# Rows 4 to 2 of the second sweep: the first blocks of the next row moved ahead of the columns

**Profile.** How to read it: one execution, slowest core, us unless ns; L and a number is a source line. 1 busy time by engine, 2 the same in 40 slices (tenths; PEclk the granted TensorE clock), 3 DMA queues, 4 the chain that set the end, 5 groups by cost and what they waited for, 6 DMA issues and landing times.

```text
span 1424.0 us, 12094 instructions
## 1 busy us (share of the span) xinstructions
PE 1402.0 (98%) x4944; PEld 554.7 (39%) x4944; DVE 756.4 (53%) x755; ACT 70.9 (5%) x118; POOL 37.6 (3%) x25
## 2 busy tenths in 40 slices
PE   6999999999999999999999999999999999999998
PEld 3433333433433343444433443434434443333333
DVE  5222533635915657829934663936826924644234
ACT  2200000000000000000001001000000000000000
POOL 2100000000000000000000000000000000000020
PEclk9999999999999999999999999999999999999999
DMA  9999999999979987957956999999999989999998
GB/s 367 420 421 421 421 422 421 422 419 423 421 294 415 396 369 306 421 217 324 383 210 253 421 400 372 388 346 423 356 366 422 397 323 423 421 422 420 400 422 339
DMA packets 77143, 542.07 MB, mean 381 GB/s; under 512 B 9376, under 2 KB 9632, under 8 KB 11552
## 3 DMA queue, kind: packets, MB, share of 16 engines
q1 hardware_dynamic: 76176, 541.10, 93.3%
q10 hardware_dynamic: 912, 0.20, 0.1%
HBM read 539.16 MB, written 2.10 MB: 380 GB/s over the span
## 4 chain that ended last, share of the span: by engine, by line
PE 93%; DMA 6%; DVE 0%; ACT 0%; issue 0%; POOL 0%; POOLq 0%
PE acc L217 60%; PE side L217 28%; DMA ring<-in_adj 6%; PE prod L275 2%; PE turned L269 1%; PE side L299 1%; PE acc L308 0%; PE acc L381 0%; DMA xres<-in_x 0%; PE prod L284 0%; PE side L308 0%; ACT cat L693 0%; POOL rstd L765 0%; DVE centred L498 0%; DVE pre L500 0%
## 5 line engine op out<-in xcount | busy, mean ns | idle before, releaser
L217 PE MATMUL acc<-ring,cat 128*128 128x512 f32 (+1 forms) x2752 | 914.2, 594 | 5.0 <-DMA ring<-in_adj 3.0
L524 DVE SCALAR_TENSOR_TENSOR tally<-ring,tally 128x1024 uint8<-128x1024 f32 x504 | 617.4, 1225 | 107.5 <-DMA ring<-in_adj 75.8
L217 PEld LDWEIGHTS acc<-ring,cat 128*128 128x128 f32 (+1 forms) x2752 | 362.5, 165 | 533.2 <-issue 520.5
L217 PE MATMUL side<-ring,cat 128*64 128x512 f32 (+1 forms) x1696 | 425.1, 595 | 1.1 <-DMA ring<-in_adj 1.1
L217 PEld LDWEIGHTS side<-ring,cat 128*64 128x64 f32 (+1 forms) x1696 | 143.4, 144 | 256.4 <-issue 252.6
L569 DVE TENSOR_TENSOR partial<-partial,side 128x512 f32<-128x512 f32 x34 | 23.4, 687 | 152.9 <-PE side L217 152.9
L521 DVE TENSOR_SCALAR tally<-ring 128x1024 uint8<-128x1024 f32 x8 | 5.6, 694 | 120.2 <-DMA ring<-in_adj 120.1
L765 POOL TENSOR_TENSOR rstd<-var,minus_half 128x8 f32<-128x8 f32 x16 | 26.2, 1638 | 1316.3 <-DVE var L504 1316.3
L547 DVE TENSOR_TENSOR pre<-acc,partial 64x512 f32<-64x512 f32 x14 | 9.7, 690 | 83.5 <-PE acc L217 83.3
L538 DVE TENSOR_TENSOR pre<-acc,partial 64x512 f32<-64x512 f32 x12 | 8.3, 688 | 79.5 <-PE acc L217 79.3
L721 ACT ACTIVATE act_t<-pre 128x512 f32<-128x512 f32 x8 | 5.0, 629 | 533.7 <-DVE pre L538 533.7
(11 more groups left out here) (62 smaller groups left out, 179.9 us busy)
## 6 DMA issues: line engine op xcount, KB each, us to landing
ring<-in_adj SPq DMA_DIRECT2D x512, 1024.0 KB, 13.1
xres<-in_x SPq DMA_DIRECT2D x8, 256.0 KB, 16.0
out<-xres SPq DMA_DIRECT2D x7, 256.0 KB, 17.5
out<-xres SPq DMA_DIRECT2D x2, 128.0 KB, 1.7
w<-in_w ACTq DMA_DIRECT2D x6, 16.0 KB, 8.8
w<-in_w ACTq DMA_DIRECT2D x2, 32.0 KB, 7.8
bias<-in_b ACTq DMA_DIRECT2D x1, 32.0 KB, 12.6
```

The source lines that it names most:

```text
L217: return nc.tensor.matmul(out, weights, ring[:, n % RING, s, half * HALF:(half + 1) * HALF], start=start, stop=False, skip_group_check=True)
L524: nc.vector.scalar_tensor_tensor(out=tally[:, row], in0=tile_in, scalar=0.0, in1=tally[:, row], op0=ALU.not_equal, op1=ALU.add).then_inc(c ...
```

**Starting point.**

| | us |
|---|---|
| median of 3 runs (1425.13 to 1425.81) | 1425.26 |
| the profiled execution: own time | 1425.84 |
| the profiled execution: span | 1424.0 |
| TensorE (PE) busy | 1402.0 (98%) |
| VectorE (DVE) busy | 756.4 (53%) |
| ScalarE (ACT) busy | 70.9 (5%) |

**Computes.**

```python
deg = jnp.maximum((adj != 0).astype(jnp.float32).sum(-1), 1.0) ** (-0.5)
h = jnp.maximum(_layernorm(x), 0.0)
x1 = tanh(concat([adj @ h, h]) @ W0)          # first hop
x2 = tanh(concat([adj @ x1, x1]) @ W1)        # second hop
x = x + x2
h2 = jnp.maximum(_layernorm(x), 0.0)
x = x + relu((h2 - deg * (adj @ h2)) @ W3 + b)
```

**Change tried.** The order of the blocks in the second sweep becomes, by step r (D is a double block, S a column block):

| r | before | after |
|---|---|---|
| 4 | S (5,5) (6,5) (7,5), then D (3,7) (3,6) (3,5) (3,4) | D (3,7) (3,6), S (5,5) (6,5), D (3,5), S (7,5), D (3,4) |
| 3 | S (4,4) to (7,4), then D (2,7) to (2,3) | D (2,7) (2,6), S (4,4) (5,4), D (2,5) (2,4), S (6,4) (7,4), D (2,3) |
| 2 | S (3,3) to (7,3), then D (1,7) to (1,2) | D (1,7) (1,6), S (3,3) (4,3), D (1,5) (1,4), S (5,3) (6,3), D (1,3), S (7,3), D (1,2) |
| 1 | S (2,2) to (5,2), then D and S by turns | the same |

The chain of row r now has its transposes and its product between the loads of the two first double blocks, and VectorE does the chain's work between the counts of those blocks. The core of the diff (the load order follows `step_blocks` too):

```diff
+def step_blocks(r, nb):
+    last = nb - 1
+    double = [(r - 1, col) for col in range(last, r, -1)]
+    single = [(down, r + 1) for down in range(r + 1, nb)]
+    if r == 1:
+        blocks, single = single[:4], single[4:] + [(down, 1) for down in range(1, 5)]
+        while double:
+            blocks += double[:1] + single[:1]
+            double, single = double[1:], single[1:]
+        return blocks + [(0, 1)] + [(down, 1) for down in range(5, nb)]
+    blocks, double = double[:2], double[2:]
+    while single or double:
+        blocks += single[:2] + double[:2]
+        single, double = single[2:], double[2:]
+    return blocks + [(r - 1, r)]
...
 # TensorE
+            for r in range(LAST - 3, 0, -1):
+                pair = acc[(r - 1) % 2]
+                pe.wait_ge(agg3_kept, 2 * (LAST - 1 - r))
+                for i, (row, col) in enumerate(step_blocks(r, NB)):
+                    if i == 0 and r > 1:
+                        stream((1, row, col), both(pair, True), {2: lambda: x2_turn(r), 3: lambda: counts(r)})
+                    elif i == 1 and r > 1:
+                        stream((1, row, col), both(pair), {1: lambda: h2_turn(r), 2: lambda: g2_product(r)})
+                    elif col > row:
+                        if col == r:
+                            g2_kept(r)
+                        stream((1, row, col), both(pair, (row, col) == (0, LAST)))
+                        summed[r - 1] = pairs[0]
...
 # VectorE
-            def count(key):
+            def count(key, some=range(PAIRS)):
                 row = key[1]
-                for c in range(PAIRS):
+                for c in some:
...
+            for r in range(LAST - 3, 0, -1):
+                x2_sum(r)
+                pending = []
+                for i, (row, col) in enumerate(step_blocks(r, NB)):
...
+                    elif i == 0:
+                        count((1, row, col), (0,))
+                        y_and_norm(r)
+                        count((1, row, col), (1,))
+                        norm_last(NB + LAST - r)
+                        count((1, row, col), (2, 3))
+                    elif i == 1:
+                        take_counts(r)
                         count((1, row, col))
+                    elif col > row:
+                        count((1, row, col))
+                        for block in pending:
+                            take_column(*block)
+                        pending = []
...
+                    else:
+                        for block in pending[:-1]:
+                            take_column(*block)
+                        pending = pending[-1:] + [(row, col)]
```

More of the change, by code:

```diff
@@ L68, in load_order @@
     blocks += [(1, last - 1, last - 1), (1, last, last - 1)]
[L69 to L73, removed]
+    blocks += [(1, last - 3, last - 1), (1, last - 3, last - 2)]
+    for r in range(last - 3, 0, -1):
+        blocks += [(1, *block) for block in step_blocks(r, nb)]
     return blocks + [(1, down, 0) for down in range(nb)]
@@ L447, in _ @@
                    {0: lambda: h2_turn(LAST - 2), 1: lambda: g2_product(LAST - 2)})
[L448 to L482, removed]
+            g2_kept(LAST - 2)
@@ new lines, in _ @@
+            stream((1, LAST - 3, LAST - 2), both(one))
+            summed[LAST - 3] = pairs[0]
+            for r in range(LAST - 3, 0, -1):
[12 more added lines that the diff above has]
+                    else:
+                        if (row, col) == (1, 1):
+                            g2_kept(1)
+                        between = {}
+                        if (row, col) == (2, 2):
+                            between = {1: lambda: counts(1), 3: lambda: x2_turn(1)}
+                        if (row, col) == (4, 2):
+                            between = {1: lambda: h2_turn(1), 3: lambda: g2_product(1)}
+                        if (row, col) == (5, 1):
+                            between = {2: lambda: x2_turn(0), 3: lambda: counts(0)}
+                        if (row, col) == (6, 1):
+                            between = {3: lambda: h2_turn(0)}
+                        if (row, col) == (7, 1):
+                            between = {1: lambda: g2_product(0)}
+                        down_column(row, col, between)
@@ L636, in _ @@
             count((1, LAST - 2, LAST - 1))
[L637 to L642, removed]
-                        count((1, row, col))
[L644 to L667, removed]
+            x2_sum(LAST - 2)
@@ new lines, in _ @@
+            y_and_norm(LAST - 2)
+            take_column(LAST - 1, LAST - 1)
+            norm_last(NB + 2)
+            take_counts(LAST - 2)
+            take_column(LAST, LAST - 1)
+            count((1, LAST - 3, LAST - 1))
+            count((1, LAST - 3, LAST - 2))
+            for r in range(LAST - 3, 0, -1):
+                x2_sum(r)
+                pending = []
+                for i, (row, col) in enumerate(step_blocks(r, NB)):
+                    if r == 1 and i == 0:
+                        y_and_norm(1)
+                        take_column(2, 2)
+                        norm_last(NB + LAST - 1)
+                        take_counts(1)
+                    elif r == 1 and i < 4:
+                        take_column(row, col)
+                    elif i == 0:
[6 more added lines that the diff above has]
+                        take_counts(r)
+                        count((1, row, col))
+                    elif col > row:
[3 more added lines that the diff above has]
+                        pending = []
+                    elif (row, col) == (5, 1):
+                        x2_sum(0)
+                        y_and_norm(0)
+                        take_column(5, 1)
+                        norm_last(NB + LAST)
+                        take_counts(0)
+                    elif (row, col) in ((6, 1), (7, 1)):
+                        take_column(row, col)
+                    else:
+                        for block in pending[:-1]:
+                            take_column(*block)
+                        pending = pending[-1:] + [(row, col)]
+                for block in pending:
+                    take_column(*block)
```

**Forecast.** The prediction took TensorE to bound the second sweep, with no matmul added or removed: 1425.3 us plus 1.2 us for 8 further changes between double and column gave 1426.5 us, range 1424.8 to 1428.8.

**Effect.** About level: a run takes 0.16% less time than it did.

The kernel after takes 1423.1 us (median of 15 runs, 1422.23 to 1424.65) against 1425.26 us before (15 runs beside them): ratio 0.9984, 95% interval 0.9977 to 0.9991, so 2.2 us less. The profiled execution took 1423.31 us, its span is 1421.4 us.

A forecast was written before the change was run, and what follows sets the result against it.

The forecast's parts named there:

- TensorE bounds the stretch: Second sweep: TensorE's pieces follow one another without a gap from 850 to 1194 us, where the change acts.
- the pauses of the loads: Same stretch: the loads pause because the ring stands full, so the pauses are not on the path.
- 8 more changes between double and column runs: Rows 4 to 2: 15 changes instead of 7, about 0.15 us each, 1.2 us more.
- a mean block of a run of four, 13.78 us: Double block's time, 55.13 / 4, set against a lone one's 13.93 us to price a change at about 0.15 us.
- VectorE does the chain's work in time with about 2 us to spare: Row's chain: counts taken near 20 us after the row's sum begins, product due at 22, so TensorE is not held up.
- the chain brings as many interruptions as before: Chain in the second sweep: as many interruptions of TensorE as before; the sum adds no time for them.
- The column load of 1.74 us: One load of a column block in the chain of waits, taken as 10.45 / 6 = 1.74 us.
- a faster time needs idle TensorE time that the rows don't show: Whole kernel: a clearly faster time would need unseen idle TensorE time; faster by over 0.2% got chance 0.04.
- the wait for loads at the end, 1.7 us, stays or grows: Very end of the sweep: TensorE's wait for a load stays at 1.7 us or grows by up to a load's part.

**Why the prediction was wrong.**

The main cause of the 2.2 us gained: TensorE changes its tile shape less often, 24 changes at the jobs of three chains fall away and 8 between runs of blocks come in. Column blocks run with tiles of 128*64, double blocks with 128*128, and so do the transposes, the counts and the product of a row's chain. Before, each of these four jobs stood alone among the loads of a column, and TensorE paid at both borders: a transpose took 0.59 us instead of 0.44, and the column's next piece 0.15 us more. The change put them among double blocks of their own shape, where three of the four cost nothing extra. With the chain moved there alone and the blocks in their old order, the kernel took 1421.97 us against 1425.3, and the stretch that the change reorders, from the last product of row 5's chain to the end of block (1,2), 3.29 us less; with the new order alone it took 1426.5 us and 1.39 us more in the stretch. The two add up to what the whole change did there: -3.29 + 1.39 = -1.90, measured -1.89 us.

Point by point:

- That TensorE bounds the stretch and the pauses of the loads are off the path: right. The loads waited 87.7 us for VectorE's counting instead of 23.0, and the kernel became faster.
- That 8 more changes between double and column runs cost 0.15 us each, 1.2 us in all: right in kind, a little small. Into a column run it is 0.15, into a double run 0.20 (the prediction subtracted a mean block of a run of four, 13.78 us, which holds a quarter of one change itself), so 4 x 0.35 = 1.40 us; leaving out the mixing of columns by twos made the stretch 1.40 us shorter.
- That VectorE does the chain's work in time with about 2 us to spare: right, 1.95 us.
- **The step that failed: "the chain brings as many interruptions as before."** Their number is the same, their price isn't: 1.21 us a step among columns, 0.10 among doubles, three steps, 3.3 us that the sum left out. The very term it priced for the blocks, the change between 64- and 128-wide tiles, it did not apply to the jobs of the chain. This was to be read in the trace before: there one product between two double blocks took 0.89 us, and one between columns 1.09. The column load of 1.74 us that the prediction took from a piece behind a transpose (10.45 / 6) holds the price too; without it a load is 1.717.
- That a faster time needs idle TensorE time that the rows don't show: wrong. The lost time stood inside the busy time, in pieces of 3.58 us that should be 3.43. A TensorE without gaps isn't at its floor.
- That the wait for loads at the end, 1.7 us, stays or grows: the 1.7 adds up the waits of a weight load (1.1) and of its matmul (0.6) for the same load, while TensorE stood still 0.60 us. In the two profiled executions this wait went from 0.60 us to none, and the end took 0.64 us less. Other kernels had it or not whatever their order (none with the old order and the counts moved beside the transpose, 0.89 us with the new order and the chain among the columns), so this part isn't settled as an effect of the change. It isn't needed for the sign: of the 2.6 us between the two profiled spans 1.89 lie in the stretch.

**What to carry to other kernels.**

Where TensorE is busy without a gap, divide each piece of the chain by its loads and compare a piece behind an interruption with one in a long run: what is over is the price of the border. Put transposes and small products beside matmuls of their own tile shape, or several of them together in one break, and count a reordering by the changes of shape that it adds and takes away. The two halves of a change can have opposite signs: here the move of the chain was worth 3.3 us and the new order cost 1.4, and only a kernel with each half alone tells that.

**What the runs showed of the hardware.**

- A change of tile shape costs TensorE 0.15 us from 128*128 to 128*64 (7.02 against 6.87 us for a column block) and 0.20 us back to a double block: a run of four blocks takes 55.13 us and one of a single block 13.93, so a load behind the first block takes 41.20 / 12 = 3.433 us, and 13.93 is 0.20 more than four of them. A transpose that is entered from 128*64 takes 0.15 us more, a product 0.20, the counts 0.11. It shows as busy time, with no wait of the matmuls beside it, at a granted clock of 1.00.
- Behind a change of shape the first weight load does not run ahead of its matmul: a transpose's began 0.43 us ahead of it among 128*128 tiles and together with it behind 128*64. Its length (0.14 us for a transpose, 0.19 for a product, 0.10 for the counts) matches the price to 0.01 us.
- Between matmuls of the same shape a job of the chain costs no more than itself, but for the counts, bfloat16 with one column each: behind them a double block's piece is 0.10 us longer (6.97 against 6.87). Why was not tried.
